# Transposing softmax probabilities through float16 parts and the DMA instead of TensorE, with the value product one head later

## What was changed

In sequences 2 to 4 the exponential is multiplied by the reciprocal of the row sum (scaled by 2^15) into a float16 high part on ScalarE, and VectorE makes the float16 low part with one multiply-and-subtract. SyncE issues two transposing DMAs for each head, each for two row tiles with both parts (128x2048 float16, 512 KB). GpSimd copies what they deliver, widened to float32, into `probT`. The value parts are scaled by 2^-15. TensorE makes the value product of head h-1 at the end of head h, and the last head's after most of the output product. The buffers of the float16 parts lie in regions of `act` and `v` that are free then. The first sequence stays as it was. The diff, cut to its core:

```diff
+PAIRS = NT // 2
+TURNED_IN_V = 13
+P_UP = float(2.0 ** 15)
...
+def v_scale(b):
+
+    return 1.0 if is_first(b) else 1.0 / P_UP
...
+        homes = ((act_at + (KC - NT) * T * 4, act_at + (2 * KC - NT) * T * 4), (v_at, v_at + 2 * NT * T * 2))
+        halves16 = [at(f"halves16_{n}", [P, NT, 2, T], F16, home[0]) for n, home in enumerate(homes)]
+        turned16 = [at(f"turned16_{n}", [P, NT, 2 * NT, P], F16, home[1]) for n, home in enumerate(homes)]
...
+        def halves_of(h):
+
+            return halves16[h >= TURNED_IN_V]
+
+        def turned_of(h):
+
+            return turned16[h >= TURNED_IN_V]
...
@@ -459,7 +480,7 @@
                 elif u == 1:
                     load_split(b, n, k_done, b * H + (H - 1 + half))
                 elif u in (2, 3) and half == 0:
...
+
+            def turn(b, h):
+
+                k = (b - 1) * H + h
+                for pair in range(PAIRS):
+                    if k:
+                        wait_apart(sp, widened, (k - 1) * PAIRS + pair + 1)
+                    wait_apart(sp, p16_lo, k * NT + 2 * (pair + 1))
+                    sp.dma_start_transpose(
+                        turned_of(h)[:, 2 * pair:2 * pair + 2, :, :].rearrange("p i n t -> p (i n) t"),
+                        halves_of(h)[:, 2 * pair:2 * pair + 2, :, :].rearrange("p i a s -> p (i a s)"))\
...
                 for h in range(2, H):
+                    if h >= 3:
+                        turn(b, h - 3)
                     if h % QUAD == 2 and h < 14:
                         load_v(b, h // QUAD + 1)
                     if h == 14:
                         load_unit(b, 0)
                     load_qk(b, h)
+                turn(b, H - 3)
                 load_unit_half(b, 1, 0)
+                turn(b, H - 2)
                 load_unit_half(b, 1, 1)
                 load_unit_half(b, 2, 0)
+                turn(b, H - 1)
                 if not last:
-                    wait_apart(sp, pt_done, b * (H * NT) + H * NT)
                     load_x_again(b + 1)
                 load_unit_half(b, 3, 0)
                 load_unit_half(b, 2, 1)
...
+            def widen(b, h):
+
+                k = (b - 1) * H + h
+                for pair in range(PAIRS):
+                    wait_apart(pool, turned_in[pair], 16 * (k + 1))
+                    pool.wait_ge(pv_done, b * H + h)
+                    rows = slice(2 * pair * P, 2 * (pair + 1) * P)
+                    nc.gpsimd.tensor_copy(
+                        probT[:, :, :, rows].rearrange("p a j (i t) -> p i (a j) t", i=2),
+                        turned_of(h)[:, 2 * pair:2 * pair + 2, :, :]).then_inc(widened, 1)
...
-                    clear_diagonal(b + 1, *range(NT))
+                for h in range(H):
+                    widen(b, h)
+                    if b < B - 1 and h < 2:
+                        clear_diagonal(b + 1, 2 * h, 2 * h + 1)
...
@@ -793,8 +843,11 @@
                 if idx == QUAD:
                     act_e.wait_ge(out_stored, b * 16 + STORE_CREDIT)
+                if b and idx in (2 * QUAD, 3 * QUAD):
+
+                    act_e.wait_ge(pv_done, b * H + idx - QUAD)
                 bk = bank[4 + idx] if idx < 4 else bank[7]
-                nc.scalar.copy(v[:, (idx // 4) % 2, 0, idx % 4, :], bk[:, :]).then_inc(v_hi, 1)
+                nc.scalar.mul(v[:, (idx // 4) % 2, 0, idx % 4, :], bk[:, :], v_scale(b)).then_inc(v_hi, 1)
...
+            def head_turned(b, h, last):
+                k = (b - 1) * H + h
+                for i in range(NT):
+                    act_e.wait_ge(nbias_ready, b * (H * NT) + (h * NT + i + 1))
+                    nc.scalar.activation(prob[:, i, :], bank[i][:, :], ACT.Exp, bias=nbias[:, i:i + 1],
+                                         scale=SCALE, accum_out=rowsum[:, i:i + 1]).then_inc(exp_done, 1)
+                if k:
+                    for pair in range(PAIRS):
+                        act_e.wait_ge(turned_in[pair], 16 * k)
+                for i in range(NT):
+                    act_e.wait_ge(rinv_ready, k * PAIRS + i // 2 + 1)
+                    nc.scalar.mul(halves_of(h)[:, i, 0, :], prob[:, i, :], rinv[:, i:i + 1]).then_inc(p16_hi, 1)
+                if h + 1 < H:
+                    qk_part(b, h + 1)
+                if FIRST_TOTAL <= h + 1 and not last:
+                    topk_count(b + 1, h + 1 - FIRST_TOTAL)
+                if h + QUAD < H:
+                    v_part(b, h + QUAD)
+                if h == 0 and not last:
+                    topk_exp(b + 1)
+                if h:
+                    o_part(b, h - 1)
+
+            def o_part(b, h):
+                act_e.wait_ge(pv_done, b * H + (h + 1))
+                nc.scalar.activation(act[:, 0, h, :], bank[6][:, :], ACT.Identity, bias=col("bv", h))\
+                    .then_inc(o_hi, 1)
+
...
                 next_count(("out", 1, 2))
                 next_count(("out", 1, 3))
+                if not is_first(b):
+                    o_part(b, H - 1)
...
-                                v[:, (idx // 4) % 2, 0, idx % 4, :].bitcast(F32), ALU.subtract).then_inc(v_lo, 1)
+                V.scalar_tensor_tensor(v[:, (idx // 4) % 2, 1, idx % 4, :], bk[:, :], v_scale(b),
+                                       v[:, (idx // 4) % 2, 0, idx % 4, :].bitcast(F32), ALU.mult, ALU.subtract)\
+                    .then_inc(v_lo, 1)
...
+            def head_turned(b, h, last):
+                k = (b - 1) * H + h
+                for i in range(NT):
+                    dve.wait_ge(scores, b * (H * NT) + (h * NT + i + 1))
+                    V.reduce_max(rowmax[:, i:i + 1], bank[i][:, :], AX.X)
+                    dve.drain()
+                    V.tensor_scalar(nbias[:, i:i + 1], rowmax[:, i:i + 1], -SCALE, None, ALU.mult)\
+                        .then_inc(nbias_ready, 1)
+                if FIRST_TOTAL <= h and not last:
+                    topk_move(b + 1, h - FIRST_TOTAL)
+                for pair in range(PAIRS):
+                    two = slice(2 * pair, 2 * pair + 2)
+                    dve.wait_ge(exp_done, b * (H * NT) + h * NT + 2 * pair + 2)
+                    V.tensor_scalar(rowsum[:, two], rowsum[:, two], 1.0 / P_UP, None, ALU.mult)
+                    dve.drain()
+                    V.reciprocal(rinv[:, two], rowsum[:, two]).then_inc(rinv_ready, 1)
+                dve.drain()
+                for i in range(NT):
+                    dve.wait_ge(p16_hi, k * NT + i + 1)
+                    V.scalar_tensor_tensor(halves_of(h)[:, i, 1, :], prob[:, i, :], rinv[:, i:i + 1],
+                                           halves_of(h)[:, i, 0, :], ALU.mult, ALU.subtract).then_inc(p16_lo, 1)
+                if h + 1 < H:
+                    qk_part(b, h + 1)
+                dve.drain()
+                if not last:
+                    topk_under_head(b + 1, h)
+                if h + QUAD < H:
+                    v_part(b, h + QUAD)
+                if h:
+                    o_part(b, h - 1)
+
+            def o_part(b, h):
+                dve.wait_ge(o_hi, b * H + (h + 1))
+                biased_lo(act[:, 1, h, :], bank[6][:, :], col("bv", h), act[:, 0, h, :]).then_inc(o_lo, 1)
+
...
+                    attn_gate(0)
                 attn_gate(1)
                 for r in range(4):
                     step_at(("out", 2, r))
...
+            def head_turned(b, h, last):
+                pe.wait_ge(q_lo, b * H + (h + 1))
+                pe.wait_ge(k_lo, b * H + (h + 1))
+                if h:
+                    pe.wait_ge(exp_done, b * (H * NT) + h * NT)
+                for i in range(NT):
+                    rows = slice(i * P, (i + 1) * P)
+                    mm3(bank[i][:, :], qk[:, 0, 0, rows], qk[:, 0, 1, rows], qk[:, 1, 0, :], qk[:, 1, 1, :],
+                        True, True).then_inc(scores, 1)
+                step = h - FIRST_TOTAL
+                if 0 <= step < HEAD_STEPS and not last:
+                    pe.wait_ge(o_lo, b * H + h)
+                    take_total(b + 1, step)
+                if h + 1 < H:
+                    qk_proj(b, h + 1)
+                if h + QUAD < H:
+                    v_tile(b, h + QUAD)
+                elif h < H - 1:
+                    if h == H - QUAD:
+                        pe.wait_ge(v_lo, b * H + H)
+                    wide(b, "out", 0, 3 * (h + QUAD - H), 3 * (h + QUAD - H) + 3, y_done)
+                else:
+                    wide(b, "out", 0, 9, KC - 2, y_done)
+                if h:
+                    attend(b, h - 1, step if not last else -1)
+
+            def attend(b, h, step):
+
+                q, m = h // QUAD, h % QUAD
+                if m == 0:
+                    pe.wait_ge(v_lo, b * H + 4 * (q + 1))
+                pe.wait_ge(o_lo, b * H + (h + 1))
+                if 0 <= step < HEAD_STEPS:
+                    pe.wait_ge(cand_ready, (b + 1) * (STEPS + 1) + (step + 2))
+                pe.wait_ge(widened, ((b - 1) * H + h + 1) * PAIRS)
+                for j in range(NT):
+                    part = slice(m * P, (m + 1) * P)
```

(68 more changed lines are left out.)

## The program it belongs to

```python
x = x + topk_mask(s * cond[:, None, :] * softmax(x) / sqrt(512))   # 5120 ones, diagonal left out
x1 = layernorm(x) * (1 + scale1) + shift1          # four sequences, 512 tokens x 512
q, k, v = split(x1 @ qkv_w + qkv_b)                # 16 heads of 128
attn = softmax(q @ k.T * 128 ** -0.5)              # 512 x 512 for each head
y = (attn @ v) @ out_w + out_b
x = x + gate1 * y
x = x + gate2 * (gelu(mod(layernorm(x)) @ ffn_w1 + ffn_b1) @ ffn_w2 + ffn_b2)
```

## Baseline

| what | value |
|---|---|
| time, median of 3 runs | 1669.45 us (1667.75 to 1669.94) |
| span of the profiled execution | 1665.9 us |
| TensorE matmuls busy | 1617.7 us (97%) |
| VectorE busy | 1163.9 us (70%) |
| ScalarE busy | 858.8 us (52%) |
| GpSimd busy | 165.8 us (10%) |
| TensorE in the chain of waits that ends last | 90% |
| granted TensorE clock | 9 tenths or more in all 40 slices |

### Its profile

The page is one execution under the profiler, slowest core; times in us unless marked ns, Lnnn a source line. Parts: engine busy times, 40 slices in busy tenths (PEclk is TensorE's granted clock), DMA queues, the critical chain, the costliest instruction groups (busy, mean ns, idle before and its releaser), DMA issues.

```text
span 1665.9 us, 22699 instructions
## 1 busy us (share of the span) xinstructions
PE 1617.7 (97%) x8277; PEld 1356.3 (81%) x8277; DVE 1163.9 (70%) x2584; ACT 858.8 (52%) x1631; POOL 165.8 (10%) x115
## 2 busy tenths in 40 slices
PE   2999999999999999999999999999999999999998
PEld 2878888888788888888878888888978888888987
DVE  7877877767786877776785877776776666665431
ACT  4656666655845455553744555554572545444240
POOL 6702221224020000000000000000000000000000
PEclk9999999999999999999999999999999999999999
DMA  7953434436755223224465133134454331332453
GB/s 285 329 223 111 165 135 149 172 139 228 274 195 224 109 77 125 104 101 152 156 235 223 62 127 121 56 127 152 152 215 177 127 126 51 127 126 77 177 209 133
DMA packets 68271, 260.55 MB, mean 156 GB/s; under 512 B 4512, under 2 KB 8768, under 8 KB 65088
## 3 DMA queue, kind: packets, MB, share of 16 engines
q1 hardware_dynamic: 67872, 258.77, 42.1%
q10 hardware_dynamic: 288, 0.33, 0.1%
HBM read 204.54 MB, written 54.54 MB: 156 GB/s over the span
## 4 chain that ended last, share of the span: by engine, by line
PE 90%; DVE 6%; ACT 2%; DVEq 1%; issue 1%; DMA 0%; SPq 0%
PE bank L1304 25%; PE bank L1306 25%; PE bank L1305 25%; PE bank L1430 7%; PE bank L1611 2%; PE bank L1521 1%; PE bank L1516 1%; PE bank L1517 1%; DVE tb L951 1%; PE bank L1333 1%; ACT prob L814 1%; DVE prob L1149 1%; ACT adj L702 1%; PE bank L1355 0%; PE bank L1352 0%
## 5 line engine op out<-in xcount | busy, mean ns | idle before, releaser
L814 ACT ACTIVATE prob<-bank,nbias 128x512 f32<-128x512 f32 x256 | 176.5, 690 | 200.8 <-DVE nbias L1146 200.8
L1304 PE MATMUL bank<-xT,w 128*128 128x512 f32 x704 | 279.6, 397 | 0.0
L1306 PE MATMUL bank<-xT,w 128*128 128x512 f32 x704 | 274.5, 390 | 0.0
L1305 PE MATMUL bank<-xT,w 128*128 128x512 f32 x704 | 274.2, 390 | 0.0
L1157 DVE TENSOR_TENSOR probT<-bank,probT 128x512 fp32r<-128x512 f32 x256 | 158.5, 681 | 25.2 <-ACT probT L824 25.1
L1140 DVE TENSOR_REDUCE rowmax<-bank 128x1 f32<-128x512 f32 x256 | 174.7, 682 | 0.2 <-issue 0.2
L1306 PEld LDWEIGHTS bank<-xT,w 128*128 128x128 f32 x704 | 132.1, 188 | 27.9
L1305 PEld LDWEIGHTS bank<-xT,w 128*128 128x128 f32 x704 | 132.3, 188 | 25.3
L1304 PEld LDWEIGHTS bank<-xT,w 128*128 128x128 f32 x704 | 132.1, 188 | 25.3
L824 ACT CAST probT<-bank 128x512 fp32r<-128x512 f32 x256 | 131.1, 603 | 17.5 <-PE bank L1430 17.5
L1110 DVE SCALAR_TENSOR_TENSOR act<-bank,small,act 128x512 fp32r<-128x512 f32 x64 | 48.0, 750 | 115.6 <-ACT act L833 115.6
(11 more groups left out here) (174 smaller groups left out, 3492.3 us busy)
## 6 DMA issues: line engine op xcount, KB each, us to landing
w<-split_weights SPq DMA_DIRECT2D x154, 1024.0 KB, 5.3
split_weights<-w SPq DMA_DIRECT2D x38, 1024.0 KB, 6.2
wraw<-weights_in SPq DMA_DIRECT2D x48, 512.0 KB, 4.1
split_weights<-xT SPq DMA_DIRECT2D x7, 1024.0 KB, 7.8
adaw<-ada_w_in SPq DMA_DIRECT2D x4, 1536.0 KB, 12.6
xr<-x_in SPq DMA_DIRECT2D x4, 1024.0 KB, 5.7
split_weights<-qk SPq DMA_DIRECT2D x3, 1024.0 KB, 7.9
adj<-x_in SPq DMA_DIRECT2D x3, 1024.0 KB, 8.2
```

The costliest lines, as they stand in the source:

```text
L814: nc.scalar.activation(prob[:, i, :], bank[i][:, :], ACT.Exp, bias=nbias[:, i:i + 1], scale=SCALE, accum_out=rowsum[:, i:i + 1]).then_inc( ...
L1304: pe.matmul(dst, w_hi_ap, x_hi_ap, start=first, stop=False)
L1305: pe.matmul(dst, w_hi_ap, x_lo_ap, start=False, stop=False)
L1306: return pe.matmul(dst, w_lo_ap, x_hi_ap, start=False, stop=last)
```

## A guess before measuring

TensorE was taken to bound the heads. From the time before, 80 us off for 768 turning products and 5 us added for late keys and the ends of the sequences gave 1594 us, range 1575 to 1700.

## Timing with the edit

The edit saved 5.0% of the run time.

| | before | after |
|---|---|---|
| median time | 1668.87 us | 1585.14 us (1584.58 to 1588.12) |
| ratio of the times | | 0.9501 (95% interval 0.9488 to 0.9515) |
| span of the profiled execution | 1665.9 us | 1583.6 us |
| heads of sequences 2 to 4, first score of head 0 to first score of head 15, summed | 690.18 us | 601.05 us |
| DMA share in these stretches | 0.30 | 0.77 to 0.79 |

The page of the kernel after: the costliest groups that answer to the earlier trace rows, and the DMA issues (columns as before). The group of turning products comes from the groups of TensorE. The two stretches in the table hold 15 heads of each sequence, and the one after holds one value product less a sequence, because that product now comes a head later: some 8 of the 89 us between them are that shift and no saving.

The account below looks back on a forecast made before the run.

Parts of the forecast that it names:

- The saving: Turning products in heads of sequences 2 to 4: dropping them saves 1.7 us a head, 80 us in all.
- the forecast head of 13.7 us: A head of sequences 2 to 4 after the change, on TensorE: some 13.7 us, from 15.4 us before.
- The loss: Late keys in the heads and the ends of the sequences: 5 us added to the time.
- The widening: GpSimd, each head: two widenings of 2048 elements at 2.1 to 5.4 us each; at most 13.5 us, which just fits.
- The strongest way to the other side: Transposing DMAs, about 9 us per 512 KB, hold heads to some 18 us: about 1795 us; chance of slower 0.34.
- The 16 us between the float16 parts and their use: Between a head's float16 parts and their value product lie about 16 us, for the transposing DMAs and widenings.

## Looking back

### Why the prediction was right, and where it was off

**The cause of the gain.** The changed kernel is 84 us faster because TensorE, which works without a gap through the heads, no longer makes 768 turning products. In the two profiled executions its matmuls are busy for 86.0 us less (1617.7 to 1531.7 us), and its idle time is 3.7 us longer (48.2 to 51.9 us). With 16 such products a head put back on TensorE and everything else left as changed, the kernel took 1669.5 us, 1.0006 (0.9996 to 1.0015) of the time before. With 12 of the 16 taken out of the old kernel in sequences 2 to 4, and nothing else done, it took 1612.4 us in place of 1669.5 us. The new order and the other engines' lighter or heavier work are no part of the gain; they are what lets the value product do without the turning.

**The saving: right, and slightly under-sized.** The prediction took 1.7 us a head, 80 us in all, from the starts of a turning product and of the product after it. The spacing of the heads gives 1.77 to 1.78 us in all three sequences, 48 x 1.77 = 85 us. In the trace of the kernel before the first matmul behind the turning starts 0.31 us ahead of the second, where the others lie 0.23 us apart; these 0.08 us belong to the turning too and were left out. The head before, read as 15.4 us, was 0.1 us short as well, since the row of its first turning held 15 of the 16 products; from first score to first score it took 15.54 us. That the forecast head of 13.7 us lies so near the measured 13.77 us is in part luck, as the two slips cancel.

**The loss: near in size, half wrong in cause.** The prediction took off 5 us for late query and key parts and for the ends of the sequences. The parts are never late in the heads: TensorE is busy for all of the 601.05 us from the first score of head 0 to the first score of head 15, summed over the three sequences. In one head the parts are finished at 618.44 us and used at 621.43 us, 3.0 us of margin where 1.5 to 2 us was reckoned. The loss that the profiles show, 3.7 us more idle time, lies at the ends: TensorE waits 3.8 us for weights in the output product behind the heads. SyncE issues those loads only when the last head's value product is done, and the new order makes that product late; the transposing DMAs had been issued 9 us or more before.

**The widening: outside the bracket, harmlessly.** The prediction gave GpSimd 2.1 to 5.4 us for the copy of 2048 elements to float32, read from a float32 copy and a strided 16-bit scaling. It takes 1.92 us. That is 0.94 us for 1000 elements of a float16 source, against 1.01 us for 1000 in the float32 copy: the plain copy had told the price, and the strided scaling had not.

**The strongest way to the other side: the right place, too high a price.** The prediction said that transposing DMAs of 9 us for 512 KB would hold each head to some 18 us and give about 1795 us. They land in 4.7 us, and their packets take about 3 us of all 16 engines. With each of them issued twice the heads took about 16 us and the kernel 1735.9 us: the change would then have lost 66 us against the 1669.5 us before. So the danger was real, and the margin smaller than the result shows: with plain traffic the DMA share of the heads was 0.30, with the transposes it is 0.77 to 0.79, and 0.97 in a head that also loads value weights. The prediction had reckoned the transposes at the rate of plain loads, with no row for it. Their packets took about twice as long for each byte, so that they stayed hidden rests on a margin which the prediction had not reckoned.

**The 16 us between the float16 parts and their use: right, and needed.** The prediction reckoned about 16 us for the lag of one head. In one head of sequence 2 the parts were finished at 617.12 us and their value product began at 632.47 us, 15.4 us later. With the value product back in its own head the kernel took 1972.4 us. TensorE then waited about 6.1 us in each of 45 heads (276.3 us), and made its products at the lower clock for a while after each wait (110 us more busy time). The lag of one head is what hides two DMAs, each of 4.7 us to landing, and a widening of 3.75 us.

### What to carry to other kernels

Here one engine worked without a gap, and taking products off it was worth their issue time: 85 us by the spacing of the heads, 84 us measured. It held because the detour had a whole head to hide in: first make the lag, then move the work. Read the price of a product from the spacing of repeated work (one head to the next), not from one start beside another. And look at the load of the engine that takes the work over in the fullest stage, not as an average: here the DMA share was 0.97 in a head with value weights, and doubling its new work turned a gain of 84 us into a loss of 66 us.

### What the runs showed of the hardware

By the time of its packets, a transposing DMA out of SBUF and into it is slow for each byte here. The packets' time in the main queue went from 42.1% of 1665.9 us to 63.1% of 1583.6 us, 298 us for 96 transposes of 512 KB: 3.1 us of all 16 engines each, about 170 GB/s. The second set of 96, with every transposing DMA issued twice, gives 3.0 us; the run with the value product in its own head (49.6% of 1970.7 us) gives 2.9 us. The plain traffic before moved 258.77 MB in 42.1% of 1665.9 us, about 370 GB/s. These figures are estimates, since they take the time of the plain packets as unchanged. Packets under 512 bytes went from 4512 to 204192, 2080 for each transpose, so one moves some 250 bytes. The Trainium skill (Advanced Engine Details and Errata, X-Bar Transpose (TRN2)) says that on this chip transposing DMAs are as fast as regular ones. The packets' times here differ by a factor of about 2, and the measurement decides. To landing the two are closer: 4.7 us for a transpose, 4.3 us for a plain load of 512 KB in the same kernel.

After a wait of 5.85 us in a 21.7 us head TensorE came back at the lower of its two clock levels: the granted clock was 0.99 before the wait and 0.50 for 3.2 us behind it. Eight products behind the first stood 0.43 us apart, those further on 0.23 to 0.25 us. A wait on TensorE can thus cost more than its own length, here 387 us for 276 us of waits.
